# A vision tower's first stage: raw patches projected with centred weights, the second norm scaled by ScalarE from the PSUM bank, its parameters applied by GpSimd

## The diff under test

The weights W are loaded first, scaled by ln1_g on VectorE (it was GpSimd), and centred: a matmul with ones gives each column's sum, and one VectorE instruction subtracts its 768th part. With centred weights the patches need no subtraction of their mean, and they are no longer divided by their standard deviation: ScalarE and GpSimd only copy the raw pixels of each channel into patch order as the channel lands, TensorE transposes them and adds each channel's share to the tokens' banks. A further matmul adds the token's standard deviation times the bias row, and one of a single column gives the deviation itself, which scales the epsilon of the second norm. VectorE takes the statistics of the second norm straight from the bank, ScalarE writes (x - mean) / std from the bank to y, and GpSimd multiplies by ln2_g and adds ln2_b. The steps of different pairs are interleaved on each engine. The tokens of an image are now ordered by column first, so the output is stored image by image (16 stores in place of 4, two of them from ScalarE's queue). In the second block, the square roots of pairs 2 and 3 are taken ahead of the router's exponentials, two pieces of TensorE feed are gone (in the prologue 30 feeding matmuls became 16, and 8 behind the bias row), and the transposes of pairs 0 and 1 with their gates have moved into the function before without a change of order. The declarations of new tiles and semaphores are left out of the diff below.

```diff
-FEED_WARM_UP = 30
+FEED_WARM_UP = 16
+FEED_PIXELS = 8
 FEED_NORM = 5
-FEED_NARROW = 3
-FEED_BETWEEN = 3
...
         def second_pe(pe):
             second_q_k(pe, SECOND, routed=False)
             transpose_lora(pe, 0)
-            keep_clock(pe, bank[6], FEED_NARROW)
             second_q_k(pe, SECOND, base=False)
...
-            keep_clock(pe, bank[5], FEED_BETWEEN)
             second_project(pe, SECOND + 3)
...
         def second_act(act):
             first_q_copy(act, SECOND)
             first_k_copy(act, SECOND)
-            std_of(act, 2)
             second_v_copy(act, SECOND)
             copy_loraT(act, 1)
             first_exp(act, SECOND, 0)
             first_exp(act, SECOND, 1)
+            first_q_copy(act, SECOND + 1)
             first_exp(act, SECOND, 2)
-            std_of(act, 3)
-            first_q_copy(act, SECOND + 1)
             first_k_copy(act, SECOND + 1)
             second_v_copy(act, SECOND + 1)
...
-            patchesT = resid[:, :, :].rearrange("p n t -> p (n t)").rearrange("p (k x w) -> p k x w", k=CHUNKS, w=GRID)
+            patchesT = resid[:, :, :].rearrange("p n t -> p (n t)")\
+                .rearrange("p (k b w h) -> p k b w h", k=CHUNKS, w=GRID, h=GRID)
...
+            def gather_patches(copy, c, a, i):
+                k = 2 * c + a
+                return copy(patches[:, w_half(i), k * P:(k + 1) * P].rearrange("p w (r s) -> p w r s", s=PATCH),
+                            pixels[:, c, BLOCKS * a:BLOCKS * (a + 1), w_half(i), :].rearrange("p r w s -> p w r s"))
+
+            def patch_bank(a, i):
+
+                return bank[2 * a + i]
+
+            def token_bank(j):
+
+                return bank[4 + j]
...
                 @block.sync
                 def _(sp):
+                    sp.dma_start(w_tok[:, :, :, :],
+                                 tok_W.rearrange("(a p c) m -> p a c m", a=2, c=CHANNELS)).then_inc(tok_w_loaded, 16)
                     for c in range(CHANNELS):
                         sp.dma_start(pixels[:, c, :, :, :].rearrange("p r w s -> p (r w s)"),
                                      x_channel(x, c)).then_inc(pix_loaded[c], 16)
-                    sp.dma_start(w_tok[:, :, :, :],
-                                 tok_W.rearrange("(a p c) m -> p a c m", a=2, c=CHANNELS)).then_inc(tok_w_loaded, 16)
+                    sp.dma_start(ln2_g[:, :], row(tok_ln2_g)).then_inc(ln2_rows_loaded, 16)
+                    sp.dma_start(ln2_b[:, :], row(tok_ln2_b)).then_inc(ln2_rows_loaded, 16)
...
-                    pool.wait_ge(tok_w_loaded, 3 * 16)
-                    pool.tensor_tensor(w_tok_g[:, :, :, :].rearrange("p a c m -> p (a c) m"),
...
+                    for c in range(CHANNELS):
+                        pool.wait_ge(pix_loaded[c], 16)
+                        for i in range(2):
+                            gather_patches(pool.tensor_copy, c, 1, i).then_inc(patches_by_pool, 1)
+
+                    pool.wait_ge(ln2_rows_loaded, 2 * 16)
+                    for j in range(PAIRS_OF_TILES):
+                        rows2 = [P, 2, DIM]
+                        pool.wait_ge(scaled_tokens, j + 1)
+                        pool.tensor_tensor(h[:, pair(j), :], y[:, pair(j), :],
+                                           ln2_g[:, :].unsqueeze(1).to_broadcast(rows2), ALU.mult).then_inc(gained, 1)
+                        pool.wait_ge(gained, j + 1)
+                        pool.tensor_tensor(h[:, pair(j), :], h[:, pair(j), :],
+                                           ln2_b[:, :].unsqueeze(1).to_broadcast(rows2), ALU.add).then_inc(h_ready, 1)
+
+                    pool.wait_ge(attn_bias_loaded, 16)
                     for j in range(PAIRS_OF_TILES):
                         pool.wait_ge(h_ready, j + 1)
                         pool.tensor_tensor(h_plus[:, 2 * j:2 * j + 2, :], h[:, 2 * j:2 * j + 2, :],
...
-                    for c in range(CHANNELS):
-                        dve.wait_ge(pix_loaded[c], 16)
-                        for w in range(GRID):
-                            last = dve.bn_stats(pix_stats[:, w, 6 * c:6 * c + 6], pixels[:, c, :, w, :])
...
-                    inverse_std(1, slice(0, GRID))
-                    for w in range(GRID):
-                        dve.tensor_scalar(patches[:, w, :].rearrange("p (a s) -> p a s", s=PATCH),
-                                          pixels[:, :, :, w, :].rearrange("p c r s -> p (c r) s"),
-                                          mean_var[:, w, 0:1], rstd[:, w:w + 1], ALU.subtract, ALU.mult)\
-                            .then_inc(patch_ready, 1)
-
+                    dve.wait_ge(tok_w_loaded, 3 * 16)
+                    weights = w_tok_g[:, :, :, :].rearrange("p a c m -> p (a c) m")
+                    dve.tensor_tensor(weights, w_tok[:, :, :, :].rearrange("p a c m -> p (a c) m"),
+                                      ln1_g[:, :, :].rearrange("p a c -> p (a c)").unsqueeze(2)
+                                      .to_broadcast([P, CHUNKS, DIM]), ALU.mult).then_inc(w_scaled, 1)
+
+                    def pixel_stats(c):
+                        dve.wait_ge(pix_loaded[c], 16)
+                        for w in range(GRID):
+                            last = dve.bn_stats(pix_stats[:, w, 6 * c:6 * c + 6], pixels[:, c, :, w, :])
+                        return last
+
+                    dve.wait_ge(column_sums_ready, 1)
+                    dve.wait_ge(w_scaled, 1)
+                    dve.scalar_tensor_tensor(out=weights, in0=bank[6][:, 0:DIM].unsqueeze(1).to_broadcast([P, CHUNKS, DIM]),
+                                             scalar=-1.0 / PIXELS, in1=weights, op0=ALU.mult, op1=ALU.add)\
+                        .then_inc(w_centred, 1)
                     dve.wait_ge(bias_row_ready, 1)
-                    dve.wait_ge(tok_rows_loaded, 4 * 16)
+                    dve.wait_ge(tok_rows_loaded, 16)
                     dve.tensor_tensor(tok_bias[:, :], bank[7][:, 0:DIM], tok_bias[:, :], ALU.add)\
                         .then_inc(bias_row_copied, 1)
...
+                    pixel_stats(0)
+                    pixel_stats(1)
+                    chain(pixel_stats(2))
+                    for w in range(GRID):
+                        last = dve.bn_aggr(pixel_mean_var[:, w, :], pix_stats[:, w, :])
+                    last.then_inc(pixel_var_ready, 1)
+                    dve.wait_ge(pixel_std_ready, 1)
+                    for j in range(PAIRS_OF_TILES):
+                        cube = [P, QUAD, GRID, GRID]
+                        dve.tensor_tensor(token_std[:, QUAD * j:QUAD * (j + 1), :, :],
+                                          ident[:, QUAD * GRID * j:QUAD * GRID * (j + 1)]
+                                          .rearrange("p (b h) -> p b h", h=GRID).unsqueeze(2).to_broadcast(cube),
+                                          pixel_std[:, :].unsqueeze(1).unsqueeze(3).to_broadcast(cube), ALU.mult)\
+                            .then_inc(token_std_ready, 1)
+
+                    def projected_tokens(w):
+
+                        return token_bank(w // 2)[:, (w % 2) * DIM:(w % 2 + 1) * DIM]
+
+                    def projected_stats(j):
+                        dve.wait_ge(tok_ready, j + 1)
+                        stds = token_bank(j)[:, 2 * DIM:2 * DIM + 2]
+                        dve.tensor_copy(shift[:, pair(j)], stds)
+                        for w in (2 * j, 2 * j + 1):
+                            last = dve.bn_stats(stats[:, w, :], projected_tokens(w))
                         chain(last)
-                        for w in tiles:
+                        dve.scalar_tensor_tensor(out=eps_tok[:, pair(j)], in0=shift[:, pair(j)], scalar=EPS,
+                                                 in1=shift[:, pair(j)], op0=ALU.mult, op1=ALU.mult)
...
+                    def token_scale(j):
+                        dve.wait_ge(std_ready, j + 1)
+                        chain(dve.reciprocal(rstd[:, pair(j)], std[:, pair(j)]))
+                        dve.scalar_tensor_tensor(out=shift[:, pair(j)], in0=mean_var[:, pair(j), 0], scalar=-1.0,
+                                                 in1=rstd[:, pair(j)], op0=ALU.mult, op1=ALU.mult)\
+                            .then_inc(scale_ready, 1)
...
+                    def token_stats_h(j):
+                        dve.wait_ge(h_ready, j + 1)
+                        for w in (2 * j, 2 * j + 1):
+                            last = dve.bn_stats(stats[:, w, :], h[:, w, :])
...
+                    projected_stats(0)
+                    projected_stats(1)
+                    token_scale(0)
+                    projected_stats(2)
+                    token_scale(1)
+                    token_stats_h(0)
+                    projected_stats(3)
+                    token_scale(2)
+                    token_stats_h(1)
+                    token_shift(0)
+                    token_scale(3)
+                    token_stats_h(2)
+                    token_shift(1)
+                    token_stats_h(3)
```

(220 more changed lines are left out.)

84 lines of the change are left out of this document (34 added, 50 removed).

## The computation

```python
def layernorm(x, g, b):
    mu = jnp.mean(x, axis=-1, keepdims=True)
    var = jnp.mean(jnp.square(x - mu), axis=-1, keepdims=True)
    return (x - mu) * jax.lax.rsqrt(var + EPS) * g + b
p = img2patches(x, 16, 16)                       # [16, 64, 768]
h = layernorm(p, ln1_g, ln1_b)
h = jnp.einsum('bsd,dm->bsm', h, W) + b          # [16, 64, 192]
h = layernorm(h, ln2_g, ln2_b)
h = h + attn(_layernorm(h), ...)    # 12 heads, 64 landmarks, 6 steps of an iterative inverse
h = h + ffn(_layernorm(h), ...)     # router over 8 experts (top 2), LoRA q/k/v, softmax attention
```

## The kernel as it stood

| | before |
|---|---|
| median of 3 runs | 295.04 us (293.54 to 296.38) |
| the profiled execution's own time | 293.37 us |
| its span in the profile | 291.6 us |
| mean granted TensorE clock, share of full speed | 0.941 |
| TensorE matmul busy | 244.5 us (84%) |
| VectorE busy | 187.7 us (64%) |
| ScalarE busy | 161.5 us (55%) |
| GpSimd busy | 48.9 us (17%) |

### Profiler output for the unedited kernel

How to read it: one execution, slowest core, us unless ns; L and a number is a source line. 1 busy time by engine, 2 the same in 40 slices (tenths; PEclk the granted TensorE clock), 3 DMA queues, 4 the chain that set the end, 5 groups by cost and what they waited for, 6 DMA issues and landing times.

```text
span 291.6 us, 15374 instructions
## 1 busy us (share of the span) xinstructions
PE 244.5 (84%) x7044; PEld 208.5 (71%) x7044; DVE 187.7 (64%) x442; ACT 161.5 (55%) x325; POOL 48.9 (17%) x55
## 2 busy tenths in 40 slices
PE   6508679867978996877799999999999998999984
PEld 2207479854756775766799999999997776887873
DVE  1469118850377859463588898888865587577870
ACT  1003922672565756153588778888724386583851
POOL 2002001210067183010000000000212013240440
PEclk9956999965899999599999999999999999999999
DMA  7999000000000000000000000000000000000011
GB/s 150 225 259 159 5 2 1 2 1 0 2 0 2 4 2 3 3 2 4 3 0 0 0 0 0 0 1 0 0 4 2 0 3 0 3 2 2 2 54 57
DMA packets 9696, 7.03 MB, mean 24 GB/s; under 512 B 5689, under 2 KB 9025, under 8 KB 9282
## 3 DMA queue, kind: packets, MB, share of 16 engines
q1 hardware_dynamic: 8256, 6.10, 9.8%
q10 hardware_dynamic: 1410, 0.50, 0.9%
HBM read 5.82 MB, written 0.79 MB: 23 GB/s over the span
## 4 chain that ended last, share of the span: by engine, by line
PE 46%; ACT 13%; DVE 12%; issue 4%; DVEq 0%
PE bank L1326 13%; PE bank L217 5%; PE bank L1330 5%; ACT square L1403 3%; ACT resid L1409 3%; PE bank L540 3%; PE bank L568 2%; DVE row_max L353 2%; PE bank L319 2%; PE bank L250 2%; DVE step L1444 2%; PE bank L283 2%; DVE expd L355 2%; PE bank L587 2%; PE bank L234 2%
## 5 line engine op out<-in xcount | busy, mean ns | idle before, releaser
L1330 PE MATMUL bank<-step,square 64*64 64x64 f32 x2400 | 75.7, 219 | 3.1 <-issue 3.1
L1330 PEld LDWEIGHTS bank<-step,square 64*64 64x64 f32 x2400 | 72.9, 135 | 3.6 <-issue 3.4
L1326 PE MATMUL bank<-resid 64*64 64x64 f32 x2304 | 72.4, 219 | 2.8 <-ACT resid L1409 2.0
L1326 PEld LDWEIGHTS bank<-resid 64*64 64x64 f32 x2304 | 70.3, 135 | 4.4 <-issue 4.2
L1444 DVE SCALAR_TENSOR_TENSOR step<-resid,square 128x512 f32<-128x512 f32 x72 | 50.7, 706 | 18.4 <-ACT square L1403 18.2
L1403 ACT COPY square<-bank 128x512 f32<-128x512 f32 x72 | 43.1, 599 | 18.8 <-PE bank L1326 18.8
L375 POOL TENSOR_TENSOR probs<-expd,row_inv 128x512 f32<-128x512 f32 x21 | 21.4, 1042 | 46.1 <-DVE row_inv L367 46.1
L1409 ACT ACTIVATE resid<-bank 128x512 f32<-128x512 f32 x46 | 28.4, 617 | 0.7 <-PE bank L1330 0.4
L353 DVE TENSOR_REDUCE row_max<-bank 128x8 f32<-128x512 f32 x24 | 16.4, 683 | 15.9 <-PE bank L250 15.9
L217 PE MATMUL bank<-yT,wT 96*96 96x256 f32 x64 | 18.2, 447 | 2.2 <-PEq L1093 1.9
L1054 PE MATMUL bank<-w_tok_g,resid 128*128 128x192 f32 x96 | 16.0, 327 | 1.9 <-ACT resid L986 1.9
(11 more groups left out here) (147 smaller groups left out, 421.8 us busy)
## 6 DMA issues: line engine op xcount, KB each, us to landing
pixels<-in_x_dram SPq DMA_DIRECT2D x3, 1024.0 KB, 12.6
out_dram<-y SPq DMA_DIRECT2D x4, 192.0 KB, 2.2
w_tok<-in_L_tok_W_dram SPq DMA_DIRECT2D x1, 576.0 KB, 18.4
qkv_raw<-in_L_attn_w_qkv_dram SPq DMA_DIRECT2D x1, 432.0 KB, 19.7
qkv_raw<-in_L_ffn_W_qkv_dram SPq DMA_DIRECT2D x1, 432.0 KB
b_raw<-in_L_ffn_B_lora_dram SPq DMA_DIRECT2D x6, 48.0 KB
proj_raw<-in_L_attn_w_proj_dram SPq DMA_DIRECT2D x1, 144.0 KB, 20.1
proj_raw<-in_L_ffn_W_proj_dram SPq DMA_DIRECT2D x1, 144.0 KB
```

What stands on the lines that cost most here:

```text
L1326: t = pe.matmul(square_bank(k)[halves[e], at], r, r, start=True, stop=True)
L1330: t = pe.matmul(power_bank(k)[halves[1 - e], at], square[halves[e], o, n, :], step[halves[e], o, n, :], start=True, stop=True)
```

## A guess before measuring

The prediction took the prologue, a serial path before the second block, as what the change mostly shortens. It summed 295.0 - 13.5 (prologue) - 2.0 (second block) = 279.5 us, range 272 to 287 us.

## Timing with the edit

The kernel now needs 3.7% less time.

The changed kernel takes 283.97 us (median; 283.15 to 284.76), the kernel before 295.01 us beside it. The ratio is 0.9626, with a 95% interval of 0.9571 to 0.9682: 11.0 us faster. The profiled execution took 283.6 us, its span is 281.9 us (before: 293.37 and 291.6). Executions of one and the same kernel differ by up to 8 us here (292.03 to 299.91 us for the kernel before, in a later set) and can fall into a faster and a slower group; medians are over all of them and ratios as a rule over the faster ones, and small parts of the change are read from stages of the traces.

The account below looks back on a forecast made before the run.

Parts of the forecast that it names:

- Loading and transposing: Prologue, weights loaded first: last channel landed at 20.5 us, its four evacuations at 0.71 us each ended near 24.5.
- The projection: Prologue, TensorE: 64 instructions left at 0.166 us, 10.6 us, plus bias matmuls and weight transposes; last pair projected near 40.
- The end of the prologue: Prologue after 40 us: ScalarE has an estimated 13 us of work left; second block starts near 54.5, 13.5 us gained.
- The table loads: Second block: two table loads of 1.28 us leave the chain, router about a microsecond later; within the 2.0 us gained.
- The stores: Output stores: being more numerous, they add half a microsecond, counted within the 2.0 us gained.
- the largest term: Prologue: the second block starts near 54.5 instead of 67.94 us, 13.5 us gained.
- the second term: Second block: table loads and feed gone, router later, stores more numerous; 2.0 us gained in all.

## Looking back

### Why the prediction was right about the prologue and wrong about the second block

The main cause of the 11 us is that the work on the pixels now runs while the channels land. With ScalarE and GpSimd waiting for the last channel before they gathered the first, and nothing else altered, the kernel took 1.0081 of the time before, and its second block started 9.1 us later (64.9 against 55.8 us, 67.9 before the change). The other 3.0 us of the prologue's gain remain without the overlap. They are put down to work taken off the serial path, such as the patches' own normalisation; no run tried which.

**Loading and transposing.** The prediction put the last channel at 20.5 us and its evacuations' end at 24.5. The channel came at 19.9, the evacuations ended at 26.9. They were priced by ScalarE's rate alone (0.71 us each; measured 2.05 us for four). What the forecast left out was the program order of two engines. ScalarE copies the last channel only from 22.43, behind the evacuations of the channel before (20.52 to 22.57), although its pixels lay there at 19.94. TensorE transposes it only from 24.23, behind matmuls that it began at 21.63 and that project the first channel.

**The projection.** The last pair was forecast for 40 us and came at 41.8. The price of 0.166 us an instruction held (16 in 2.7 us), as did about 1 us for the bias matmuls of a pair (1.2). The later start above, 2.4 us, is the miss, and 0.6 of it was made up.

**The end of the prologue.** The prediction let ScalarE's queue set it, 13 us of work behind 40 us, for a second block at 54.5. It came at 56.4, so the gain was 11.6 us and not 13.5. The stretch itself has the forecast length (14.6 us against 14.5), so what the prologue missed arose ahead of it. That ScalarE's queue alone sets it is not borne out. ScalarE is busy for 11.4 of the 14.6 us, and with the scalings, 3.6 us of its work in all, moved to VectorE, the stretch grew by 0.7 us. In the trace the first pair was projected by 29.7 us, but its plain norm waits until 44.2, since its inverse deviation stands behind the last pair's statistics in VectorE's program:

```profile
41.89 0.62 DVE L994 BATCH_NORM_STATS2 stats<-bank 128x6 f32<-128x192 f32 x2
...
43.84 0.13 DVE L1020 RECIPROCAL rstd<-std 128x2 f32<-128x2 f32 x1
44.01 0.16 DVE L1021 SCALAR_TENSOR_TENSOR shift<-mean_var,rstd 128x2 f32<-128x2 f32 x1
```

From there the four pairs drain, their transposed tokens ready at 47.6, 50.3, 53.1 and 55.7 us, 2.7 us apart, with TensorE at a granted clock of 0.50 (its level of 1.2 GHz) between 50 and 55 us. That both bind, this order up to 44.2 us and ScalarE's work behind it, fits the run with the scalings on VectorE: there the first pair's plain norm began 1.4 us later behind the last projection, and the stretch behind it was 0.8 us shorter. No run moved the first pair's inverse deviation ahead, so what that would give stays open.

**The table loads.** Here the step failed. The prediction read two table loads of 1.28 us in the chain of waits and took them as a gain of their length, less a microsecond for the later router and half of one for the stores; its 2.0 us leave 0.9 us for the feed, which no row priced. Four loads did go (six before in this stage, two after, 5.1 us of ScalarE's time). But the router's first exponential came 1.9 us later against the inverse's last squaring matmul, and behind it only 1.0 us was given back. The trace puts the 1.9 us in two places. The root of pair 1, now behind the copy of pair 0's transposed tokens, begins 15.7 us behind that matmul instead of 14.6, and the copy of pair 1's tokens ends 18.2 us behind it instead of 17.3. The other microsecond is the roots of pairs 2 and 3 with a wait of 0.49 us for their statistics on VectorE. With the old order and the feed put back, the stretch from that matmul to the last add took 78.9 us, as before the change, instead of 79.4 to 79.8; no run parted the two places. The feed's removal gave nothing that the trace shows: the first piece, 0.65 us, lay beside ScalarE's copy of the transposed LoRA values (loraT), which the next matmul waits for (0.92 us from transpose to matmul before, 0.90 after). The second lay beside such a wait too (1.78 us from the last matmuls on probsT to the last projection before, 1.86 after). The Trainium skill (ScalarE: Activation LUTs, § Rules for kernel authors) advises to group functions by table set. The advice saved the loads here, but not the time, because the grouping made an urgent exponential wait for roots that nobody needed yet. The Trainium skill (ScalarE: Activation LUTs, § What ACT_TABLE_LOAD costs) prices a load at 1283 ns, and this trace agrees with 1.28 us. Its figure of about 2.66 us for a switch with its drain is not borne out: with the old order the copy ahead ended at 214.43 and the exponential began at 215.75, 1.32 us later.

**The stores.** Forecast at a cost of 0.5 us, measured at 1.56. This term was mis-sized. With four stores put back, which leaves the tokens of an image in another order, the end came 2.96 us behind the start of the last add instead of 4.52. The last two stores, on ScalarE's queue, take 1.94 us to issue, where one store of a whole pair took 0.37; the landing behind it, 2.0 us, is the same. The prediction gave no working for its half microsecond, and the issues of the last stores stand in the path even with two queues. The Trainium skill (DMA: Bandwidth & Descriptors, § Issuing engines are not separate DMA queues) says that issuing from several engines saves only issue time; here even two queues needed more of it than one queue with one store.

**The sum.** Predicted: 13.5 + 2.0 us gained. In the traces: 11.6 from the prologue, 0.6 up to the inverse's last squaring matmul, 0.9 lost from there to the last add, 1.6 lost in the stores, 9.7 of span; the medians differ by 11.0. The prologue without the rest of the change took 0.9593 of the time before, the whole change beside it 0.9664. So the range of 272 to 287 us held because the largest term was nearly right and the range wide enough: the second term had the wrong sign, and both errors went the same way, 4.5 us in the medians.

### What to carry to other kernels

Where a kernel's first stage waits for data in parts, write the algebra so that work can begin on each part before the statistics of the whole are known; here centred weights and a late scale did that, and the overlap carried 9 of the prologue's 12 us. A cost that stands in the chain of waits is not a gain of its length when it is removed: follow what the reordering makes wait, and price the new chain's next step. Splitting the last pair's store in four made the tail 1.56 us longer here, even on two queues, so where the layout is free, let the last piece leave in one instruction.

### What the runs showed of the hardware

A store of one image, 48 KB from 64 partitions, takes 603 ns to issue on SyncE's queue, a store of four images, 192 KB from 128 partitions, 392 ns (medians). On ScalarE's queue the two stores of images took 624 and 1275 ns. So the cost of an issue did not go down with its bytes; the stores differ in shape too, and no run parted the two.

TensorE's granted clock fell around the end of the landmark attention by an amount that changed from execution to execution. TensorE is busy 6.3 to 6.6 of 10 us there between 100 and 110 us. From 110 to 120 us the granted clock was 0.97 in the changed kernel and 0.69 in the one with four stores, whose program is the same up to the end; its inverse began at 122.0 us instead of 119.5, although its second block had begun 0.6 us earlier. In a trace of the changed kernel itself that took 288.08 us, the granted clock was 0.67 from 110 to 130 us, and the inverse began 68.3 us behind the second block (55.8 to 124.1), against 63.1 us in its execution of 283.6 us. That is 3 to 5 us of spread in a kernel in which parts of the change are worth 1 to 2. Why one execution is granted less than another stays open.
